# Mixture of experts in slots: the second product of slot s-2 is moved ahead of the transposes and first products in TensorE's order

## The edit

In TensorE's order of the slot loop, `expert_down(s - 2)` moves from behind `expert_up(s)` to the head of iteration s, ahead of `transpose_rows(s + 1)` and `expert_up(s)`. The order of the other engines, the buffers and the waits stay as they are.

```diff
             expert_of(0)
             transpose_rows(0)
             for s in range(SLOTS):
+                if s >= 2:
+                    expert_down(s - 2)
                 if s + 1 < SLOTS:
                     transpose_rows(s + 1)
                 expert_up(s)
-                if s >= 2:
-                    expert_down(s - 2)
             expert_down(SLOTS - 2)
             expert_down(SLOTS - 1)
             pe.wait_ge(y_ready, SLOTS)
```

## The program it belongs to

```python
def _L0_ffn_ref(x, router_w, experts_bias, w1, w3, w2, sw1, sw3, sw2):
    D, H, E, K, S = (128, 256, 8, 2, 1)
    ...
    sg = jnp.einsum('td,sdh->tsh', xf, sw1)
    su = jnp.einsum('td,sdh->tsh', xf, sw3)
    shared_out = jnp.einsum('tsh,shd->td', jax.nn.silu(sg) * su, sw2)
    logits = xf @ router_w.T + experts_bias
    rw, sel = jax.lax.top_k(logits, K)
    rw = jax.nn.softmax(rw.astype(jnp.float32), axis=-1).astype(x.dtype)
    cw = (jax.nn.one_hot(sel, E, dtype=x.dtype) * rw[..., None]).sum(axis=1)
    g = jnp.einsum('td,edh->teh', xf, w1)
    u = jnp.einsum('td,edh->teh', xf, w3)
    eo = jax.nn.silu(g) * u
    moe_out = jnp.einsum('te,teh,ehd->td', cw, eo, w2)
    return (moe_out + shared_out).reshape(b, l, d)
...
x = x + 0.5 * _L0_ffn_ref(_layernorm(x, axis=-1), ...)
```

## The kernel as it stood

| what | value |
|---|---|
| time before, median of 3 runs | 1438.11 us (1434.56 to 1439.27) |
| the profiled execution, its own time | 1433.65 us |
| span of the profile | 1431.8 us |
| PE busy | 1081.6 us (76%) |
| DVE busy | 1043.4 us (73%) |
| ACT busy | 711.8 us (50%) |
| POOL busy | 871.2 us (61%) |
| slots of the first mixture (first activation to end of last send) | 122.4 to 229.4 us |
| slots of the second mixture, last send starts | 1094.2 us |

### Its profile

One profiled execution on the slowest core, in us unless ns is written; L12 is line 12 of the kernel. 1 busy time (PEld: TensorE's weight loads), 2 busy tenths in 40 slices (PEclk: granted clock), 3 DMA queues, 4 the chain that ended last, 5 costly groups with the idle time before them and its releaser, 6 DMA issues. The chain is left out here.

```text
span 1431.8 us, 32408 instructions
## 1 busy us (share of the span) xinstructions
PE 1081.6 (76%) x11602; PEld 824.0 (58%) x11602; DVE 1043.4 (73%) x2612; ACT 711.8 (50%) x1276; POOL 871.2 (61%) x1028
## 2 busy tenths in 40 slices
PE   2746991589888898888888883754993396999878
PEld 1425771356666666666666652433772295777667
DVE  6855884588888888888888855763884764888773
ACT  4713551156665666666666664622552263444254
POOL 4774774346666666666666664774774242888852
PEclk9967996689999999999999996986997697999989
DMA  9223321001000000011000000114333000000001
GB/s 256 98 76 98 108 80 37 22 24 24 24 24 24 24 24 24 23 24 24 24 23 17 16 2 4 47 52 115 106 90 124 28 1 1 1 1 1 1 16 45
DMA packets 63882, 62.75 MB, mean 44 GB/s; under 512 B 10992, under 2 KB 53392, under 8 KB 63344
## 3 DMA queue, kind: packets, MB, share of 16 engines
q1 hardware_dynamic: 54288, 39.66, 10.6%
q0 software_dynamic: 9440, 21.02, 4.4%
HBM read 28.10 MB, written 24.17 MB: 37 GB/s over the span
## 5 line engine op out<-in xcount | busy, mean ns | idle before, releaser
L1427 ACT ACTIVATE diff_prob<-diff_st_ps 128x512 f32<-128x512 f32 x384 | 227.9, 600 | 186.6 <-PE diff_st_ps L1691 184.9
L1379 POOL TENSOR_SCALAR_AFFINE_SELECT diff_prob<-diff_prob 128x256 f32<-128x256 f32 (+1 forms) x384 | 189.5, 503 | 206.0 <-ACT diff_prob L1427 205.3
L1537 DVE TENSOR_REDUCE diff_q_pack<-diff_s_ps 128x2 f16<-128x512 f32 (+1 forms) x384 | 259.7, 691 | 69.6 <-PE diff_s_ps L1674 67.9
L363 POOL DMA_INDIRECT exp_ys<-moe_y_sb,moe_dest x156 | 150.3, 963 | 79.4 <-ACT moe_y_sb L457 42.5
L346 POOL DMA_INDIRECT exp_xs<-moe_xh,moe_rows x128 | 129.8, 1014 | 47.6 <-issue 38.0
L1674 PE MATMUL diff_s_ps<-diff_k_one,diff_qT 128*128 128x128 f16 (+1 forms) x1024 | 152.5, 253 | 0.0
L1691 PE MATMUL diff_st_ps<-diff_qmT,diff_k_one 128*128 128x256 f16 (+1 forms) x1024 | 148.2, 248 | 1.4 <-ACT diff_prob L1427 1.3
L1714 PE MATMUL diff_ot_ps<-diff_prob,diff_v 128*32 128x128 f32 x3072 | 127.2, 284 | 13.7 <-POOL diff_prob L1379 8.9
L1363 POOL TENSOR_TENSOR diff_rms<-diff_ms,all_neghalf 128x8 f32<-128x8 f32 x64 | 104.8, 1638 | 3.3 <-DVE diff_ms L1561 1.7
L1674 PEld LDWEIGHTS diff_s_ps<-diff_k_one,diff_qT 128*128 128x128 f16 x1024 | 93.2, 102 | 22.9 <-issue 4.6
L1714 PEld LDWEIGHTS diff_ot_ps<-diff_prob,diff_v 128*32 128x32 f32 x3072 | 74.6, 111 | 50.8 <-issue 24.3
(11 more groups left out here) (299 smaller groups left out, 3092.9 us busy)
## 6 DMA issues: line engine op xcount, KB each, us to landing
moe_xg<-exp_xs SPq DMA_DIRECT2D x78, 130.0 KB
diff_k_one<-diff_kT SPq DMA_DIRECT2D x128, 64.0 KB, 2.0
moe_yg<-exp_ys SPq DMA_DIRECT2D x9, 512.0 KB, 4.3
diff_yg<-exp_ys SPq DMA_DIRECT2D x14, 256.0 KB, 2.9
exp_ys<-moe_y_sb,moe_dest POOLq DMA_INDIRECT x156
all_x<-in_x SPq DMA_DIRECT2D x4, 512.0 KB, 4.8
moe_up<-in_w SPq DMA_DIRECT2D x16, 128.0 KB, 3.8
exp_xs<-moe_xh,moe_rows POOLq DMA_INDIRECT x128
```

What stands on the lines that cost most here:

```text
L363: nc.gpsimd.indirect_dma_start(out=ew.ys, out_offset=bass.IndirectOffsetOnAxis(ap=dest[:, s, j:j + 1], axis=0), in_=y_sb[:, s % YR, j], in ...
L1379: nc.gpsimd.affine_select(out=pr, in_=pr, compare_op=ALU.is_ge, fill=0.0, base=0, pattern=[[0, n], [1, P]], channel_multiplier=-1).then_in ...
L1427: nc.scalar.activation(prob[:, u % RING], st_ps[:, u % 2], ACT.Exp, scale=SCALE).then_inc(exp_ready, 1)
L1537: nc.vector.tensor_reduce(q_pack[:, par, j, m0:m0 + n, 3 * HD], s_ps[:, u % 2].rearrange("p (m k) -> p m k", m=n), op=ALU.max, axis=AX.X, ...
```

## Timing with the edit

Run time went up by 2.4%.

The changed kernel takes 1470.82 us (median), the kernel before 1436.72 us in the same series: ratio 1.0237, interval 1.0226 to 1.0249, 34 us slower. The prediction said slower, 1455 us, 1446 to 1465: the direction held, the time lies outside the range and the added time is about twice the forecast.

A forecast was written before the change was run, and what follows sets the result against it. Two stages of 39 slots, paced by TensorE and ended by GpSimd's sends: 13.7 us lost a stage, about 5.6 hidden, some 8 left, 16 in all; 1438 + 16 + 1 for restarts = 1455 us, range 1446 to 1465.

The forecast's parts named there:

- the direction: Whole kernel: the change makes it slower, chance 0.88; same 0.10, faster 0.02.
- this loop: TensorE's slot loop: transposes, activation, copy, second product take 2.82 us instead of 2.46, 13.7 us over 38 slots.
- transposes to activation: First term of the loop in each slot, from TensorE's transposes to ScalarE's activation: 1.14 us.
- activation to the end of the copy: Second term of the loop, on ScalarE in each slot: 0.87 us.
- second product to the next transposes: Last term of the loop, on TensorE in each slot: 0.76 us.
- the hand-over from the copy to TensorE: Third term of the loop, from the copy's end to the second product's weights: about 0.05 us, an estimate.
- restarts of a stalled TensorE: Added on top of the two stages' loss for TensorE starting again after stalls: 1 us in all.
- how much GpSimd's sends hide: End of each stage: sends trail TensorE, hiding about 5.6 us of its loss and leaving some 8 us a stage.
- The slot of before: TensorE's period per slot in the kernel before, read from transposes at 170.11 and 172.57: 2.46 us.
- The strongest way to the other side: Only VectorE's low half holds TensorE: 0.19 us a slot, 7.2 a stage, 5.6 hidden, about 1441 us; no separate chance given.

## Looking back

### Why the prediction was wrong, and what was right in it

**The main cause.** The loss comes from a loop of dependences that the new order closes. In the new order the second product that follows the first products of slot s is that of s-1, and it writes the output buffer that still holds slot s-3. ScalarE empties that buffer only behind the activation of slot s, and that activation needs slot s's first product. TensorE therefore waits for ScalarE in every slot: a slot takes 3.02 us instead of 2.53, in two stages of 39 slots. Moving only the copy ahead of the activation, in TensorE's new order, took the kernel from 1470.8 to 1452.7 us; moving also VectorE's low half ahead of two small operations took it to 1439.5 us, against 1435.4 for the kernel before in that series. Moving the low half alone changed nothing (1470.9 us), so the copy is the first link and the low half the second.

**Right: the mechanism and the direction.** The prediction named this loop, with TensorE waiting for the copy and the low half 0.17 to 0.19 us behind it as the weaker link. Both are as forecast: in the changed kernel the copy ends at 171.95 and the low half at 171.78. Three of its four terms held: transposes to activation 1.14 us (forecast 1.14), activation to the end of the copy 0.87 (0.87), second product to the next transposes 0.74 (0.76).

**Wrong: the hand-over from the copy to TensorE.** The prediction took 0.05 us from the end of the copy to the first weight load, as an estimate without a row of a waiting TensorE behind it. It measured 0.24 us in most slots of the first stage, 0.27 in the one at 172 us and 0.25 on average. That is 0.20 us more in each slot, 7.6 us a stage. With the second product's weights at a fixed address the hand-over fell to 0.11 us, the second product from 0.74 to 0.64 us, the slot to 2.76 us and the kernel to 1455.3 us: most of the excess is address work that stands behind the wait. In the old order TensorE hardly stood still there (0.3 us in all between 140 and 215 us), and this work was done beside earlier matmuls: the first weights start at 171.81 us, with the last u matmul still running (171.79 to 172.06). The Trainium skill, page "Perfetto Trace Analysis", section "Tensor Engine Instruction (MATMUL, LD_WEIGHTS)", says that a matmul sits through its wait in a queue after the sequencer has pushed it; its section "Sequencer-only Instruction (DRAIN, etc)" has the sequencer itself sit through the wait of such an instruction. The traces agree with the second: the wait for the copy is an instruction of the sequencer (171.99 us, 0.04 us behind the copy's end), and the register instruction (172.12) and the weights (172.22) come only behind it. No run here shows the first: with fixed addresses too the wait for the copy was an instruction of the sequencer. The 1 us that the prediction added for restarts of a stalled TensorE had no row behind it either, and no run shows such a cost beside this hand-over.

**Wrong: how much GpSimd's sends hide.** The prediction read 5.6 us of slack per stage from the last send ending at 229.39 us and the last copy at 221.02. But that copy had itself waited 1.28 us for a send to free its buffer, and from 190 us on nine sends of the kernel before were released by the copy that they needed, so GpSimd had hardly a backlog there to hide a stall of TensorE. The first of them:

```profile
190.11 0.96 POOL L363 DMA_INDIRECT exp_ys<-moe_y_sb,moe_dest  x1 [0.70 <-ACT moe_y_sb L457]
```

Only 1.5 us was hidden: from the last activation to the end of the last send 12.94 us before, 11.43 us after. The copies trail the activations by three slots, so the last four come within 3.9 us of each other (from 237.93 to 241.85 in the changed kernel) and their eight sends, 1.26 us apart, stand in line: some 10 us of the tail is there in both kernels. The time between the last copy and the last send is not slack when the copies come in a burst. That is 4.1 us a stage.

**A smaller term with the other sign.** The slot of before was read from one instance, 2.46 us; its mean between activations 5 and 37 is 2.53 us. That overstated the growth by 0.07 us a slot, 2.7 us a stage. The sum is then 8.1 (the forecast of 13.7 less 5.6) + 7.6 + 4.1 - 2.7 = 17.1 us a stage, where 18.05 us was measured in the first stage. Most of the rest lies in its first five slots, which took 10.89 us before and 14.12 us after: 0.65 us more each, where later slots took 0.49 more.

**The strongest way to the other side** was that only the low half holds TensorE, with the sends hiding most of it, 1441 us. With the low half alone moved earlier the time stayed at 1470.9 us, so this condition did not hold. Its price was too low as well: with the copy out of the loop and the low half the next link the kernel still took 1452.7 us.

### What to carry to other kernels

Moving a consumer one step earlier in one engine's order shortens the distance to everything that it depends on, its output buffer too: go through each wait of the moved work and look where, in the other engine's order, the operation that releases it stands. If a wait begins to bind, its price is the whole loop, hand-over included, and the hand-over is dearer where address work from registers stands between the wait and the first matmul (0.24 to 0.27 against 0.11 us here). Slack in front of a queue of sends is to be read from the last operation that paces it to the end, not from the last copy.

### What the runs showed of the hardware that was not expected

- A wait on TensorE with a register instruction between it and the first weights, which works out their address, cost 0.24 us in most slots from the end of ScalarE's copy to the first weight load, and 0.11 us with fixed addresses. With the register instruction itself waiting, for VectorE's low half, it was 0.13 us in most slots.
- In each slot of the kernel before TensorE's weight loads pause for about 0.30 us where the next expert's number is loaded into a register. The load takes 0.30 us and the whole chain of register work 0.73 us (170.45 to 171.18); the next weights start 0.05 us behind it. With each slot's four transposes made twice, 0.22 us more of weight loads went into this pause: the slot stayed at 2.53 us, and the kernel took 1439.7 us against 1437.7.
